# Layer 0 of a two-layer convolution kernel: some DMA issues move from SyncE to GpSimd and ScalarE

## What was changed

The load of x for a step is issued by GpSimd, behind the sum of the step before and ahead of the pooled sum; the pooled sum of a tile is made one step later (lag POOLED + 1), ahead of the sum of x1. ScalarE issues, at the end of its list of each step, the stores of x1 and of the upward maxima, and then the four stores of maximum rows. SyncE keeps the window loads and the stores of the mean rows.

```diff
--- before.py
+++ after.py
@@ -342,13 +342,6 @@
 
                     def body(img, j, u):
 
-                        if got := stage(img, j, u, POOLED):
-                            at, t, n = got
-                            wait(sp, x1s, n - UNROLL + 1)
-                            passed(sp, passed_sp)
-                            sp.dma_start(xs[:, u, :].rearrange("p (r w) -> p r w", w=W),
-                                         x_rows[bass.ds(P * at, P), bass.ds(first_row(t), ROWS)]).then_inc(x_loaded[u], 16)
-
                         if got := stage(img, j, u, WINDOW):
                             at, t, n = got
                             k = (u - WINDOW) % 2
@@ -370,15 +363,6 @@
                                     sp.dma_start(win[LANES * r + tap:LANES * (r + 1):SHIFTS, k, :, HALO - tap:HALO - tap + W],
                                                  rows).then_inc(win_loaded[k], 16)
 
-                        if got := stage(img, j, u, SUMMED):
-                            at, t, n = got
-                            v = slot(u, SUMMED)
-                            sp.wait_ge(up_rows, ROWS * (n + 1))
-                            passed(sp, passed_sp)
-                            here = bass.ds(P * at, P), bass.ds(first_row(t), ROWS)
-                            sp.dma_start(x1_rows[here], fs[:, v, :].rearrange("p (r w) -> p r w", w=W)).then_inc(x1_stored[v], 16)
-                            sp.dma_start(up_dram[here], ups_rows[:, v % UPS]).then_inc(up_stored[v % UPS], 16)
-
                         if got := stage(img, j, u, MAPPED):
                             at, t, n = got
                             k = (u - MAPPED) % 2
@@ -388,13 +372,6 @@
                             for r in range(ROWS):
                                 sp.dma_start(maps[images, bass.ds(HALO + first_row(t) + r, 1), 1].rearrange("a r w -> (a r) w"),
                                              mean_rows[LANES * r:LANES * r + SET, k, :]).then_inc(maps_stored[k], 16)
-                            sp.wait_ge(maxes_out, n + 1)
-                            passed(sp, passed_sp)
-                            for r in range(ROWS):
-                                sp.dma_start(maps[images, bass.ds(HALO + first_row(t) + r, 1), 0].rearrange(
-                                    "a r (k w) -> (r k) a w", w=LANES),
-                                    max_rows[WB * r:WB * (r + 1), k, :].rearrange("p (a w) -> p a w", w=LANES)
-                                    ).then_inc(maps_stored[k], 16)
 
                     steps(sp, body)
                     for v in range(UNROLL):
@@ -408,25 +385,32 @@
                 def _(pool):
                     def body(img, j, u):
 
-                        if got := stage(img, j, u, ADDED):
+                        if got := stage(img, j, u, POOLED):
+                            at, t, n = got
+                            wait(pool, x1s, n - UNROLL + 1)
+                            pool.dma_start(xs[:, u, :].rearrange("p (r w) -> p r w", w=W),
+                                           x_rows[bass.ds(P * at, P), bass.ds(first_row(t), ROWS)]).then_inc(x_loaded[u], 16)
+
+                        if got := stage(img, j, u, POOLED + 1):
                             _, _, n = got
-                            v = slot(u, ADDED)
-                            pool.wait_ge(products_a, n + 1)
-                            pool.wait_ge(products_b, n + 1)
-
-                            wait(pool, up_rows, ROWS * n)
-                            pool.tensor_tensor(fs[:, v, :], fs[:, v, :], xs[:, v, :], ALU.add).then_inc(x1s, 1)
-
-                        if got := stage(img, j, u, POOLED):
-                            _, _, n = got
-                            rows = grw(xs[:, u, :])
-                            pool.wait_ge(x_loaded[u], 16 * (img * NJ + j + 1))
+                            v = slot(u, POOLED + 1)
+                            rows = grw(xs[:, v, :])
+                            pool.wait_ge(x_loaded[v], 16 * (uses(img, j, u - POOLED - 1, UNROLL) + 1))
                             wait(pool, pool_sums, n)
                             pool.tensor_tensor(pair_sum[:, :, :], rows[:, :, 0], rows[:, :, 1], ALU.add).then_inc(x_pair_sums, 1)
                             pool.wait_ge(x_pair_sums, n + 1)
                             wait(pool, gate_ins, n)
                             pairs = pair_sum[:, :, :].rearrange("p g (w d) -> p g w d", d=2)
                             pool.tensor_tensor(pool_sum[:, :, :], pairs[:, :, :, 0], pairs[:, :, :, 1], ALU.add).then_inc(pool_sums, 1)
+
+                        if got := stage(img, j, u, ADDED):
+                            _, _, n = got
+                            v = slot(u, ADDED)
+                            pool.wait_ge(products_a, n + 1)
+                            pool.wait_ge(products_b, n + 1)
+
+                            wait(pool, up_rows, ROWS * n)
+                            pool.tensor_tensor(fs[:, v, :], fs[:, v, :], xs[:, v, :], ALU.add).then_inc(x1s, 1)
 
                     steps(pool, body)
 
@@ -489,6 +473,27 @@
                                            gate_in.rearrange("p g w -> p (g w)").unsqueeze(2).broadcast_to([P, W, 2]), ACT.Sigmoid,
                                            scale=gate_scale[:, bass.ds(at, 1)],
                                            bias=gate_bias[:, bass.ds(at, 1)]).then_inc(gates, 1)
+
+                        if got := stage(img, j, u, SUMMED):
+                            at, t, n = got
+                            v = slot(u, SUMMED)
+                            act.wait_ge(up_rows, ROWS * (n + 1))
+                            passed(act, passed_act)
+                            here = bass.ds(P * at, P), bass.ds(first_row(t), ROWS)
+                            act.dma_start(x1_rows[here], fs[:, v, :].rearrange("p (r w) -> p r w", w=W)).then_inc(x1_stored[v], 16)
+                            act.dma_start(up_dram[here], ups_rows[:, v % UPS]).then_inc(up_stored[v % UPS], 16)
+
+                        if got := stage(img, j, u, MAPPED):
+                            at, t, n = got
+                            k = (u - MAPPED) % 2
+                            images = bass.ds(SET * at, SET)
+                            act.wait_ge(maxes_out, n + 1)
+                            passed(act, passed_act)
+                            for r in range(ROWS):
+                                act.dma_start(maps[images, bass.ds(HALO + first_row(t) + r, 1), 0].rearrange(
+                                    "a r (k w) -> (r k) a w", w=LANES),
+                                    max_rows[WB * r:WB * (r + 1), k, :].rearrange("p (a w) -> p a w", w=LANES)
+                                    ).then_inc(maps_stored[k], 16)
 
                     steps(act, body)
```

More of the change, by code:

```diff
@@ L409, in body @@
                     def body(img, j, u):
+                        if got := stage(img, j, u, POOLED):
[8 more added lines that the diff above has]
+                            pool.wait_ge(x_loaded[v], 16 * (uses(img, j, u - POOLED - 1, UNROLL) + 1))
+                            wait(pool, pool_sums, n)
+                            pool.tensor_tensor(pair_sum[:, :, :], rows[:, :, 0], rows[:, :, 1], ALU.add).then_inc(x_pair_sums, 1)
+                            pool.wait_ge(x_pair_sums, n + 1)
+                            wait(pool, gate_ins, n)
+                            pairs = pair_sum[:, :, :].rearrange("p g (w d) -> p g w d", d=2)
+                            pool.tensor_tensor(pool_sum[:, :, :], pairs[:, :, :, 0], pairs[:, :, :, 1], ALU.add).then_inc(pool_sums, 1)
                         if got := stage(img, j, u, ADDED):
```

## The computation

```python
def layer0(x, mlp_w, mlp_b, conv_w, conv_b, convout_w, convout_b):   # of _gn(x)
    xb = x.reshape(B, C, H // 2, 2, W // 2, 2)
    gate = sigmoid((max(xb, (3, 5)) + mean(xb, (3, 5))) * mlp_w + 2 * mlp_b)
    product = (xb * gate[:, :, :, None, :, None]).reshape(B, C, H, W)
    fs = conv1x1(concatenate([product, x], axis=1), conv_w) + conv_b
    maps = concatenate([max(fs, axis=1), mean(fs, axis=1)], axis=1)
    return sigmoid(conv7x7(maps, convout_w) + convout_b) * fs

def layer1(x, W, b):                                                  # of _gn(x)
    x_con = concatenate([x, *cummax_in_four_directions(x)], axis=1)
    return einsum('bchw,oc->bohw', x_con, W) + b

x = x + layer0(_gn(x), ...)
x = x + layer1(_gn(x), ...)
```

## The kernel as it stood

| | before |
|---|---|
| time, median of 3 | 7781.2 us (7776.27 to 7785.44) |
| profiled execution, its own time | 7713.69 us |
| its span | 7712.0 us |
| granted TensorE clock, mean | 0.892 |
| busy: PE, DVE, ACT, GpSimd | 5393.3, 6474.9, 2752.4, 2639.0 us |

### Profiler output for the unedited kernel

How to read it: one execution, slowest core, us unless ns; L and a number is a source line. 1 busy time by engine, 2 the same in 40 slices (tenths; PEclk the granted TensorE clock), 3 DMA queues, 4 the chain that set the end, 5 groups by cost and what they waited for, 6 DMA issues and landing times. The chain is left out here.

```text
span 7712.0 us, 192111 instructions
## 1 busy us (share of the span) xinstructions
PE 5393.3 (70%) x72024; PEld 2075.4 (27%) x72024; DVE 6474.9 (84%) x6987; ACT 2752.4 (36%) x3334; POOL 2639.0 (34%) x1812
## 2 busy tenths in 40 slices
PE   0002776777776776767676676678888888888888
PEld 0001222222222222222222222223333333333333
DVE  9997777777777677777777777689999999999999
ACT  0001544545444454444444444422222222222222
POOL 0001444444444444444444444422222222222222
PEclk9999888878887887888878887889999999999999
DMA  9994666666666666666666666599888888888886
GB/s 412 422 428 191 224 225 228 228 227 225 225 227 220 213 231 219 221 219 230 216 222 227 217 217 221 204 323 324 304 313 306 309 310 287 308 311 304 313 306 228
DMA packets 557866, 2040.83 MB, mean 265 GB/s; under 512 B 159424, under 2 KB 159808, under 8 KB 426096
## 3 DMA queue, kind: packets, MB, share of 16 engines
q1 hardware_dynamic: 474736, 1762.42, 64.6%
q0 software_dynamic: 82432, 268.70, 9.0%
HBM read 1208.47 MB, written 822.28 MB: 263 GB/s over the span
## 5 line engine op out<-in xcount | busy, mean ns | idle before, releaser
L602 PE MATMUL banks<-win,wa 32*32 32x512 f32 x32768 | 2613.9, 729 | 1188.5 <-DMA win<-maps 1157.2
L418 POOL TENSOR_TENSOR fs<-fs,xs 128x2048 f32<-128x2048 f32 x256 | 1162.1, 4539 | 2004.6 <-DVE ups_rows L550 2001.1
L566 DVE TENSOR_REDUCE pool_max<-xs 128x256 f32<-128x1024 f32 x512 | 600.4, 1214 | 1005.3 <-DMA xs<-in_x 1005.0
L612 PE MATMUL banks<-xs,w_mix_now 32*32 32x512 f32 x8192 | 1342.8, 718 | 95.4 <-DVE gated L575 62.6
L789 ACT ACTIVATE yt<-banks,st 128x512 f32<-128x512 f32 x1024 | 649.0, 685 | 1983.9 <-PE banks L827 1873.3
L602 PEld LDWEIGHTS banks<-win,wa 32*32 32x32 f32 x32768 | 896.9, 115 | 1578.9 <-issue 1533.5
L765 POOL DMA_DIRECT2D out_y<-yt x1024 | 604.3, 593 | 2048.1 <-ACT yt L789 2013.3
L439 ACT ACTIVATE banks<-banks,vecs 128x1024 f32<-128x1024 f32 x512 | 557.2, 1088 | 2079.9 <-PE banks L602 2079.9
L612 PE MATMUL banks<-gated,w_mix_now 32*32 32x512 f32 x8192 | 1233.3, 663 | 0.0
L425 POOL TENSOR_TENSOR pair_sum<-xs 128x1024 f32<-128x1024 f32 x256 | 602.2, 2352 | 982.5 <-DMA xs<-in_x 981.0
L550 DVE TENSOR_TENSOR ups_rows<-fs,ups_rows 128x512 f32<-128x512 f32 x1024 | 705.7, 689 | 31.4 <-POOL fs L418 5.1
(11 more groups left out here) (84 smaller groups left out, 5527.4 us busy)
## 6 DMA issues: line engine op xcount, KB each, us to landing
xa<-in_x SPq DMA_DIRECT2D x128, 2048.0 KB, 24.4
xs<-in_x SPq DMA_DIRECT2D x256, 1024.0 KB, 6.2
x<-fs SPq DMA_DIRECT2D x256, 1024.0 KB, 4.0
ups<-ups_rows SPq DMA_DIRECT2D x256, 1024.0 KB, 6.4
xt<-x SPq DMA_DIRECT2D x256, 1024.0 KB, 8.2
up<-ups SPq DMA_DIRECT2D x128, 2048.0 KB, 11.7
out_y<-yt POOLq DMA_DIRECT2D x1024, 256.0 KB, 9.0
win<-maps SPq DMA_DIRECT2D x2048, 64.0 KB, 3.2
```

The source lines that it names most:

```text
L418: pool.tensor_tensor(fs[:, v, :], fs[:, v, :], xs[:, v, :], ALU.add).then_inc(x1s, 1)
L602: last = pe.matmul(banks[lanes(a), 4 + 2 * e + g, :], wa[lanes(r), h, e, :], win[lanes(r), (u - ATTEND) % 2, place, SHIFTS * h:SHIFTS * h ...
L612: last = pe.matmul(banks[lanes(a), 2 * e + g, :], w_now[lanes(a), i, :], src[lanes(a), W * (2 * g + e):W * (2 * g + e + 1)], start=(i == 0 ...
```

## Expected

It took SyncE's full issue list, about 17 us a step in layer 0, as the bound. At 14.5 us a step, 2.5 x 256 = 640 us come off 7781 us, giving about 7130 us, range 6880 to 7480.

## On the chip

Run time went up by 3.6%.

The changed kernel takes 8062.3 us (8053.3 to 8078.2) against 7779.1 us for the kernel before: ratio 1.0364, 95% interval 1.0347 to 1.038. It is slower, by about 283 us. The profiled execution spans 8076.6 us against 7712.0.

A forecast was written before the change was run, and what follows sets the result against it.

The forecast's parts named there:

- SyncE's list of issues: Layer 0: SyncE's issues fill the step of about 17 us; the change leaves it about 11 us.
- the window chain gets looser: Layer 0: ACT stores the maxima right behind the gate and not 11 us later, so the window chain loosens.
- issues on ScalarE: Layer 0: ACT gets at most 3.9 us of issue a step on 8.2 busy, so about 12 us.
- way to end slower: ACT, gate to next sigmoid: 1 us issues, waits and late maxima add over 6 us; 17.6 us a step, 7930 us; slower 0.10.
- forecast sum: Whole kernel: 2.5 us a step x 256 = 640 us less than 7781 us, given as about 7130 us.
- one issue on an engine with room: Layer 0, load of x: GpSimd, busy 7.9 us a step, gets one issue.

## Looking back

### Why the prediction was wrong

**The outcome and its main cause.** The change made the kernel 3.6% slower (8062.3 us against 7779.1), where 8% faster had been forecast. The main cause is the order of the issues on ScalarE: the four 8 KB stores of maximum rows stand behind the two 1 MB stores of x1 and of the upward maxima, and the window loads of the next tiles wait for their landing. From the last of those four issues to the first window load it takes 7.2 us in the mean, against 2.2 us in the kernel before. With nothing changed but the order of the two blocks on ScalarE, maximum rows first, the ratio against the kernel before is 0.9589 and not 1.0364, 7.7 points apart, and TensorE's wait for windows falls from 785.9 to 248.2 us in 2500 us.

**Read rightly: what is full before.** The prediction took SyncE's list of issues as the limit of layer 0, with TensorE waiting for windows and VectorE for x. The changed kernel bears out that these issues can be taken off SyncE: window loads and mean rows are 9.3 us a step there, and VectorE's wait for x, 607.3 us in 2500 us, is gone. But the time didn't fall with it. VectorE waits 769.5 us for a sigmoid instead, and TensorE's wait for windows rises from 4.7 to 5.8 us a step.

**The step that failed: "the window chain gets looser".** It reasoned that ScalarE stores the maxima right behind the gate, some 11 us earlier than SyncE did, and allowed 2 us a step for the queueing behind 1 MB stores and all other losses together. The chain got tighter. From the maximum rows being ready in SBUF to the landing of the window loads that need them it was 25.2 us in the kernel before and is 27.9 us in the changed one: the first store is issued 8.5 us sooner (3.9 us behind the rows being ready, not 12.4), and the rest takes 11.3 us longer, above all the last packet of the maximum rows, 5.6 us behind their last issue and not 0.9, and the landing of the window loads, 5.7 us behind their last issue and not 1.8. SyncE's wait for the map stores (maximum and mean rows, one semaphore) rises from 78.0 to 1034.2 us in 2500 us, 7.7 us a step of 18.5; a part of that passes before ScalarE has issued them. The time that SyncE no longer spent issuing became time in which it waited. The Trainium skill, DMA: Bandwidth & Descriptors, says under "Issuing engines are not separate DMA queues" that DMAs of all engines run on the same 16 DMA engines and that issuing from several saves only the issuing engine's time. The run with ScalarE's stores moved alone is in line with that: it took 7745.4 us against 7719.2, a ratio of 1.0031. The same page, "Queues, rings and completion order", says that a DMA engine takes the descriptors of one ring in order; the 5.6 us to the last packet behind 2 MB, against 1.7 us with the 2 MB behind it, fit that.

**The term that was too small: issues on ScalarE.** The prediction gave at most 3.9 us a step, from rows in which four maximum rows took SyncE 1.85 us. They took ScalarE 4.2 us (1.06 us each) and all its issues 5.4 us. The rows of before held the warning: there the four mean rows, which stood behind the same large stores, took 4.29 us, and the maximum rows behind them 1.85. With the maximum rows first on ScalarE one takes 0.65 us again. The prediction named 1 us an issue together with a late landing as its way to end slower, and gave it 7930 us and a chance of 0.10. It put both into ScalarE's chain up to the next sigmoid; the runs put most of the loss into the window chain. (Its forecast sum is slightly off besides: 7781 less 640 us is 7141, not 7130.)

**How much is the hold and how much the landing.** With the good order kept and ScalarE held 5.5 us a step by extra activations, as long as in the changed kernel, the ratio rises only from 0.9589 to 0.9777. So the hold of ScalarE is worth about 1.9 of the 7.7 points there, and the rest goes with the late maximum rows: with them first, the windows have landed 20.8 us after the maximum rows were ready, and not 27.9. The hold was measured in the faster kernel, where the rows land early; in the changed one it may weigh somewhat differently, and this wasn't tried. TensorE's granted clock is 0.89 and not 0.81 in the faster order (3000 to 4000 us); how much of the gain comes by that was not separated.

**The load of x was not free.** The prediction counted it as one issue on an engine with room. By itself, with all stores on SyncE, the load on GpSimd made the kernel 1.7% slower (7862.5 us against 7719.2); GpSimd's new order without the load changed nothing (ratio 1.0006). In the kernel before, x was issued behind the maximum rows on the same engine, an issue of 0.5 us within the 1.6 us that their landing took behind their last issue, so moving it took nothing off the chain. On GpSimd it goes out behind its sum, wherever SyncE is: the last packet of the maximum rows comes 1.5 us behind their last issue and not 0.9, the window loads land 2.8 us behind theirs and not 1.8, and the wait for the landing of the maximum rows rises from 78.0 to 260.3 us in 2500 us. That its transfer gets in the way of those stores and loads is what this suggests; whether it is the time of the issue or the other queue was not separated.

**What stays open.** The two halves cost 0.3% and 1.7% alone and 3.6% together. The traces show where they add up to more: the window loads land 1.8 us behind their last issue in the kernel before, 2.8 and 2.4 us with one half, 5.7 us with both. Why they do is not shown. With the maximum rows on SyncE and the large stores on ScalarE the ratio is 1.0124, though ScalarE is hardly held: there SyncE's own list comes to 12.5 us of issues and 3.2 us of waiting for the maximum rows, and the window loads land 5.4 us behind their last issue, so getting the large stores out of the queue was not enough by itself. The good order on ScalarE with the load of x left on SyncE was not run.

### What to carry to other kernels

Before you move DMA issues to another engine, ask of each small store who waits for its landing, and put it ahead of the large transfers that nobody waits for; the same issues on the same engines were 3.6% slower in one order and 4.1% faster in the other. The duration of these issues went with their place in the queue and not with their shape (1.06 and 0.65 us for the same store): take the price of an issue from a row in which it stands behind the same traffic. And an issue that stands inside a wait of its engine, as the load of x did, costs nothing there, so moving it frees nothing, and here it lost 1.7%.

### What the runs showed of the hardware

An 8 KB store took ScalarE 1.06 us to issue behind two stores of 1 MB and 0.65 us ahead of them; the two stores of 1 MB themselves took 0.36 and 0.86 us. Taking time on the issuing engine and landing late came together: from the last issue of the maximum rows to the first window load it was 7.2 us behind the large stores and 3.9 us ahead of them (means over 130 and 155 steps), and to the last packet 5.6 and 1.7 us. Window loads, too, cost SyncE more in the kernels in which other engines issue the large transfers: 0.77 us each in the kernel before, 0.85 in the changed one, 0.92 with the maximum rows first on ScalarE, at a DMA share of 0.64, 0.61 and 0.76. They landed 1.8, 5.7 and 4.8 us behind their last issue. TensorE's granted clock between 3000 and 4000 us was 0.81 before and after, and 0.89 in the faster order, in which PE was busy 747 of 1000 us and not 614.
